# First attention by key in natural head order, last group's values in two halves

**Trace summary.** The page is one execution under the profiler, slowest core; times in us unless marked ns, Lnnn a source line. Parts: engine busy times, 40 slices in busy tenths (PEclk is TensorE's granted clock), DMA queues, the critical chain, the costliest instruction groups (busy, mean ns, idle before and its releaser), DMA issues.

```text
span 183.4 us, 2811 instructions; the slowest of 8 cores (180.3 to 183.4 us)
## 1 busy us (share of the span) xinstructions
PE 166.9 (91%) x1120; PEld 97.8 (53%) x1120; DVE 72.7 (40%) x185; ACT 50.8 (28%) x103; POOL 29.3 (16%) x50
## 2 busy tenths in 40 slices
PE   7998979889987999999999999987798898999993
PEld 2485758447542244444355444452466577389882
DVE  6346454512527950211011102105175515554864
ACT  2231242255003000502202211287603453154000
POOL 4660000000100031000000000002999500100000
PEclk9999999999576999999999999999999999999998
DMA  7898999999500000999999999970000000000000
GB/s 145 230 308 291 284 379 339 305 329 329 214 4 0 4 0 4 275 300 298 323 345 298 356 325 327 342 297 5 5 0 0 4 0 4 0 0 5 0 29 29
DMA packets 4337, 30.88 MB, mean 168 GB/s; under 512 B 666, under 2 KB 932, under 8 KB 2148
## 3 DMA queue, kind: packets, MB, share of 16 engines
q1 hardware_dynamic: 4304, 30.69, 52.6%
q10 hardware_dynamic: 20, 0.01, 0.0%
HBM read 30.43 MB, written 0.26 MB: 167 GB/s over the span
## 4 chain that ended last, share of the span: by engine, by line
PE 70%; DVE 10%; DMA 8%; ACT 7%; issue 2%; SPq 1%; ACTq 0%; POOLq 0%; POOL 0%; DVEq 0%
PE ps L996 13%; PE ps L1089 10%; PE ps L713 7%; DMA wso_s<-in_ws_out 7%; PE ps L1020 5%; PE ps L699 5%; PE ps L720 4%; PE ps L815 4%; PE ps L802 3%; PE ps L861 3%; ACT probs L379 2%; PE ps L973 2%; PE ps L872 2%; PE ps L1007 2%; DVE top L599 2%
## 5 line engine op out<-in xcount | busy, mean ns | idle before, releaser
L699 PE MATMUL ps<-zerosb 128*128 128x512 bf16 x95 | 30.9, 456 | 3.6 <-DVE zerosb L523 1.0
L996 PE MATMUL ps<-gu_s,qk 128*64 128x512 f32 x128 | 30.5, 600 | 0.0
L379 ACT ACTIVATE probs<-ps 128x512 f32<-128x512 f32 (+1 forms) x32 | 15.5, 545 | 20.6 <-PE ps L720 20.6
L699 PEld LDWEIGHTS ps<-zerosb 128*128 128x128 bf16 x95 | 9.2, 113 | 19.2 <-issue 5.8
L623 DVE TENSOR_TENSOR probs<-probs,ps 128x512 f32<-128x512 f32 x8 | 5.5, 688 | 34.2 <-PE ps L996 32.7
L294 POOL TENSOR_SCALAR rs<-mv 128x2 f32<-128x2 f32 x4 | 0.8, 191 | 108.8 <-DVE mv L477 108.8
L1020 PE MATMUL ps<-wd_s,probs 128*64 128x256 f32 x128 | 15.2, 381 | 0.0
L996 PEld LDWEIGHTS ps<-gu_s,qk 128*64 128x64 f32 x128 | 8.3, 136 | 12.4 <-issue 11.7
L428 ACT ACTIVATE probs<-ps 128x512 f32<-128x512 f32 x8 | 4.8, 598 | 32.0 <-PE ps L996 32.0
L492 DVE TENSOR_REDUCE minus_max<-ps 128x4 f32<-128x1024 f32 x8 | 9.7, 1225 | 9.1 <-PE ps L713 9.1
L1020 PEld LDWEIGHTS ps<-wd_s,probs 128*64 128x64 f32 x128 | 8.9, 137 | 6.7 <-issue 3.1
(11 more groups left out here) (197 smaller groups left out, 251.3 us busy)
## 6 DMA issues: line engine op xcount, KB each, us to landing
gu_s<-in_gate_up SPq DMA_DIRECT2D x8, 2048.0 KB, 17.1
wd_s<-in_down SPq DMA_DIRECT2D x8, 1024.0 KB, 19.2
w_s<-in_w SPq DMA_DIRECT2D x1, 2048.0 KB, 14.2
wsi_s<-in_ws_in SPq DMA_DIRECT2D x1, 512.0 KB, 10.2
w_s<-in_w1s SPq DMA_DIRECT2D x1, 512.0 KB, 10.7
xs<-in_x SPq DMA_DIRECT2D x1, 256.0 KB, 3.2
wk_s<-in_wk SPq DMA_DIRECT2D x1, 256.0 KB, 4.2
ctxT_s<-in_ctxT SPq DMA_DIRECT2D x1, 256.0 KB, 5.5
```

Source lines behind the costliest of these rows:

```text
L379: act.activation(probs[g % 2][:, h, 0:width], bank(B_BANKS[m])[:, 0:width], ACT.Exp).then_inc(a["p_ok"], 1)
L699: pe.matmul(bank(b).rearrange("p (a b) -> p a b", a=4), zerosb[:], bcast(zerosb[:], 1, 4), start=True, stop=True, skip_group_check=True)
L996: last = pe.matmul(bank(banks[j % 2])[64 * e:64 * e + 64, :], xin[:, d, 2 * pair + e, :], gu_s[j % GU_SLOTS][:, w, e, d, :], start=(d == 0 ...
```

**Starting point.**

- time, median of 3 runs: 183.95 us (182.51 to 184.57)
- the profiled execution's own time: 185.15 us
- its span, slowest core (core 1): 183.4 us
- spans of the 8 cores: 180.3 to 183.4 us
- mean granted TensorE clock: 0.969 to 0.981 on cores 0 to 3, 0.989 to 0.991 on cores 4 to 7
- TensorE busy: 166.9 us (91%)
- VectorE busy: 72.7 us (40%)
- ScalarE busy: 50.8 us (28%)
- GpSimd busy: 29.3 us (16%)
- TensorE's share of the chain that ended last: 70%

**Reference program.**

```python
# x, ctx: (8, 256, 256); 16 heads of width 16
x = x + tanh(g_xattn[0]) * attention0(layernorm(x), ctx, ctx, mask)   # projections Wq, Wk, Wv with biases, key mask
x = x + tanh(g_ffn[0])   * expert_choice_ffn(layernorm(x))            # 8 experts, each takes its best 64 tokens
x = x + tanh(g_xattn[1]) * attention1(layernorm(x), ctx, ctx)         # no projections, causal
x = x + tanh(g_ffn[1])   * shared_and_routed_ffn(layernorm(x))        # top 2 of 8

# either attention, for each head:
scores = q @ k.T / 4;  p = softmax(scores);  o = p @ v
```

**Modification.** The order of the heads by key becomes a table by layer: 0 to 15 in the first attention, the old order in the second. In both, the last group's values are computed in the form of the other groups, in halves of two heads, copied by ScalarE and turned; `values_by_query` goes.

```diff
--- before.py
+++ after.py
@@ -51,7 +51,7 @@
 V_BANK = VM
 TURNED_Q = (4, 5, 6, VM)
 
-B_HEADS = (2, 3, 0, 1, 6, 7, 4, 5, 8, 9, 10, 11, 12, 13, 14, 15)
+B_HEADS = (tuple(range(NH)), (2, 3, 0, 1, 6, 7, 4, 5, 8, 9, 10, 11, 12, 13, 14, 15))
 B_BANKS = (4, 5, 6, 4, 5, 6, 4, 5, 6, 4, 5, 0, 1, 2, 6, 3)
 OUT = (4, 4, 5, 0)
 OUT_FREE = (10, 10, 11, 12)
@@ -368,17 +368,18 @@
             def exponentials(layer):
 
                 a, width = A[layer], (2 * S, S + P)[layer]
-                for m, n in enumerate(B_HEADS):
+                for m, n in enumerate(B_HEADS[layer]):
                     g, h = divmod(n, GH)
                     act.wait_ge(a["b_ps"], m + 1)
                     if g >= 2:
                         act.wait_ge(a["pv_ps"], g - 1)
                     elif layer and m == 0:
-                        act.wait_ge(A[0]["o_ps"], NG)
+                        act.wait_ge(A[0]["pv_ps"], NG)
                         act.wait_ge(gatedT_ps, TT)
                     act.activation(probs[g % 2][:, h, 0:width], bank(B_BANKS[m])[:, 0:width], ACT.Exp).then_inc(a["p_ok"], 1)
                     if m in VALUES_COPIED:
                         take_values(layer, VALUES_COPIED.index(m))
+                take_values(layer, NG - 1)
 
             def take_values(layer, g):
                 a = A[layer]
@@ -605,7 +606,7 @@
 
             dve.wait_ge(pos_ps, 1)
             chain.then(dve.tensor_tensor(slot[:], bank(4)[:, 0:TT * NE].rearrange("p (t e) -> p t e", t=TT), sel[:], ALU.mult))
-            dve.wait_ge(A[0]["o_ps"], NG)
+            dve.wait_ge(A[0]["pv_ps"], NG)
             for e0, e1_ in ((0, 2), (2, NE)):
                 for t in range(TT):
                     dve.tensor_tensor(onehot[:, t, e0:e1_, :], bcast(slot_no[:], 1, e1_ - e0), bcast(slot[:, t, e0:e1_], 2, CAP),
@@ -715,7 +716,7 @@
 
             def score_by_key(layer, m, t):
 
-                n = B_HEADS[m]
+                n = B_HEADS[layer][m]
                 j, g, lo = HW * (n % GH), n // GH, layer * t * P
                 return pe.matmul(bank(B_BANKS[m])[:, t * S:t * S + S - lo], k_t[layer][j:j + HW, g, t * P:(t + 1) * P],
                                  q_t[j:j + HW, g, lo:S], start=(layer == 0), stop=True, skip_group_check=True)
@@ -748,7 +749,7 @@
                     bank_is_free(layer, keyed[0])
                     keep_warm(warm, B_BANKS[keyed[0]])
                 for m in keyed:
-                    pe.wait_ge(a["qm_ok"], B_HEADS[m] // GH + 1)
+                    pe.wait_ge(a["qm_ok"], B_HEADS[layer][m] // GH + 1)
                     bank_is_free(layer, m)
                 heads = [2 * p + i for p in pairs for i in range(2)]
                 for t in range(TT * layer):
@@ -784,39 +785,26 @@
                                         minus_max[g % 2][:, t, :, :].rearrange("p h w -> p (h w)"), ident[:])
                 last.then_inc(a["mm_ps"], 1)
 
-            def values(layer, g):
+            def values(layer, g, heads=(0, 1, 2, 3)):
                 a = A[layer]
                 if layer:
                     pe.wait_ge(a["v_in"], 1)
                 elif g == 0:
                     pe.wait_ge(v_ok, 1)
                     pe.wait_ge(const_pool, N_CONST_V)
-                pe.wait_ge(a["p_ok"], GH * (g + 1))
+                pe.wait_ge(a["p_ok"], GH * g + heads[-1] + 1)
                 if g == 0:
                     pe.wait_ge(a["qm_ok"], 3)
                 else:
                     pe.wait_ge(a["ot_ok"], g)
                 for t in range(TT):
                     lo = layer * t * P
-                    for hh in range(GH):
+                    for hh in heads:
                         last = pe.matmul(bank(VM)[32 * hh:32 * hh + 32, lo:S], v_aug[layer][:, t, GH * g + hh, :],
                                          probs[g % 2][:, hh, t * S:t * S + S - lo], start=(t == 0), stop=(t == TT - 1),
                                          skip_group_check=True)
-                last.then_inc(a["pv_ps"], 1)
-
-            def values_by_query(layer, h):
-
-                a, n = A[layer], GH * (NG - 1) + h
-                pe.wait_ge(a["p_ok"], n + 1)
-                for t in range(TT):
-                    tiles = range(t + 1 if layer else TT)
-                    for k in tiles:
-                        first = k * S + (t - layer * k) * P
-                        last = pe.matmul(bank(OUT[-1])[:, t * P + HW * h:t * P + HW * (h + 1)],
-                                         probs[(NG - 1) % 2][:, h, first:first + P], v_aug[layer][:, k, n, :],
-                                         start=(h == 0 and t == 0 and k == 0), stop=(k == tiles[-1]), skip_group_check=True)
-                if h == GH - 1:
-                    last.then_inc(a["o_ps"], 1)
+                if heads[-1] == GH - 1:
+                    last.then_inc(a["pv_ps"], 1)
 
             def turn_output(layer, g):
                 a = A[layer]
@@ -844,10 +832,10 @@
             def last_groups(layer):
 
                 values(layer, 2)
-                for h in range(GH - 1):
-                    values_by_query(layer, h)
+                values(layer, 3, (0, 1))
                 turn_output(layer, 2)
-                values_by_query(layer, GH - 1)
+                values(layer, 3, (2, 3))
+                turn_output(layer, 3)
 
             pe.wait_ge(zeros_ok, 1)
             keep_warm(WARM_START, 7)
@@ -930,6 +918,7 @@
 
             def warm_through_norm(layer, i):
 
+                pe.wait_ge(A[layer]["ot_ok"], NG)
                 keep_warm(WARM, VM)
                 for ready, n in ((A[layer]["x_ok"], len(OUT_PARTS)), (mv_ok[i], TT), (rs_ok[i], 1)):
                     pe.wait_ge(ready, n)
```

**After the run.** Change in run time: -1.4%.

The changed kernel took 181.42 us in the median of 6 executions, the lowest 180.15 us; the kernel before took 183.63 us (6 executions, 182.51 to 184.57). The ratio is 0.9857, with a 95% interval of 0.9817 to 0.9898: faster by 1.4%, 2.6 us of 183.6. Executions in which some cores ran at a lower clock for long (202.02 and 182.28 us here, mostly 195 us and more in the experiments) are left out of every ratio. The other four took 180.15, 180.51, 180.68 and 182.15 us, the last of them the profiled one.

The account below looks back on a forecast made before the run. TensorE was taken to bound most of the first attention, with VectorE's maxima and ScalarE's exponentials between its steps. Gains of 2.6 + 0.9 + 0.1 + 0.6 = 4.2 us gave 179.8 us, range 178.0 to 182.2 us.

Parts of the forecast that it names:

- the mechanism: First attention's steps: head pairs in the same two row groups take 2.00 us, pairs in different groups 1.14 us.
- the first term: First attention: the new head order shortens four steps, two by 0.86 us each, two by about 0.43 us; 2.6 us.
- The two terms for the new form of the last values: End of both attentions: last group's values as 32-partition products gain about 0.9 us in the first, 0.1 us in the second.
- The last values of the first attention, predicted to give 0.9 us: End of first attention: halves at 0.9 us each, plus copy and two transposes of some 0.9 us, replace 2.87 and 1.69 us.
- The second attention, predicted to gain 0.1 us: End of second attention: the new form of the last values gains about 0.1 us, as causality makes this attention cheaper.
- The clock, predicted to give 0.6 us: Warming through the norm: denser products keep the clock up on most cores, VectorE bounds 1.5 us earlier; counted 0.6 us.
- That all later stages move with the start: Everything behind the first attention and norm starts earlier by the whole gain, 4.2 us in sum.
- two of the four terms: The last values' new form: about 0.9 us in the first attention and about 0.1 us in the second.
- The rival of the prediction: Before the norm: idler TensorE halves the clock, 6 us of work double, about 186 us; slower by over 1% 0.04.

**Why the prediction was right about the steps and too high in its sum.**

Measured is a ratio of 0.9857 (0.9817 to 0.9898), 2.6 us, with 181.42 us in the median; predicted were 179.8 us, a gain of 4.2 us, with a range of 178.0 to 182.2 us. The direction, the mechanism and the first term held. The two terms for the new form of the last values did not, and what the clock is worth stays open.

**The main cause is the order of the heads.** In four steps of the first attention two heads by query and two by key shared their two row groups and ran one pair after the other, 2.00 us; in natural order they use all four groups and overlap, 1.14 us. The prediction took 0.86 us from two of these steps and 0.43 us from the other two, 2.6 us; the traces show 2.56 us from the first step to the third group's values (8.11 + 12.86 us before, 6.03 + 12.38 us after). With only two of the four steps reordered those two took 1.15 us, the other two stayed at 2.0 us, and 1.23 us were gained up to the projection of the values. With the order alone changed, the mean span over the cores was 177.8 us (two executions), that of the whole change 177.9 us (four) and that of the kernel before 180.0 us (four): in the mean of the cores the order is the whole gain. The Trainium skill, TensorE: Matmul & The Clock Gate, section "The mechanism" under the packing of small matmuls, says that weight loads overlap products in flight only where the row group differs; the 1.15 and 1.99 us of neighbouring steps of one kernel agree with that.

**The last values of the first attention, predicted to give 0.9 us, give nothing where the clock stays up.** This step was mis-sized. It put a half of two heads at 0.9 us; a half takes 1.06 us, the same as four heads together (1.07 us). With the 0.59 us that the first half waits for ScalarE's copy, which the sum didn't have, two halves, a copy and a turn come to as much as the products by query: from the third group's values to the output it is 5.01 us, and 4.93 us by query at full clock. With the new order and the last values by query, the way from the projection of the values to the copy of the norm was 21.8 or 21.9 us on the cores whose clock stayed up, and with the halves it was 21.8 to 22.0 us. In one piece behind the last exponential the way is 21.4 or 21.5 us, which shows that the halves lost what the form could have brought. The term also rested on 1.69 us for the last head, which was the length at half clock: at full clock that head takes 0.98 us, so 0.7 us of the expected gain belonged to the clock. Nor does the 0.9 us follow from the prediction's own figures: 2.87 + 1.69 us against 0.9 + 0.9 + 0.9 us would give 1.9 us.

**The second attention, predicted to gain 0.1 us, loses 0.35 us**, 31.0 to 31.35 us on every core. There causality spared the products by query a quarter of their number (24 instructions in place of 32), and each half is followed by a wait for ScalarE. With the old form put back in this attention alone it was 31.0 us again, and with the last values in one piece as well.

**The clock, predicted to give 0.6 us, behaved as forecast, but its worth in the time isn't settled.** After the products by query of the last group the granted clock fell in the norm, on six of eight cores before and on twelve of sixteen with the order alone, and stayed at 1.00 on all 24 traced cores whose last values came in halves. Where it is down throughout, the way through the norm is 23.7 us and not 21.8, 1.9 us. But with the new last values alone, in the old order, the time was that of before or a little above (ratio 1.0031, 0.9995 to 1.0067), and the mean span over the cores 180.9 us against 180.2 us, although the clock stayed up: the 0.35 us of the second attention stands against it, and the rest is not explained. The form alone doesn't decide it either: with two of the steps reordered and the old last values the clock fell on one core of eight, with the last values in one piece on three. What TensorE did before the fall were the products by query, 128 weight columns loaded for 32 moving ones, with the engine busy throughout; that these lower the clock is argued, not shown. The sum 2.56 - 0.35 = 2.2 us leaves about 0.4 us of the measured 2.6 us for the clock and chance.

**That all later stages move with the start is so only in part.** The expert layer keeps its 49.4 to 49.5 us on every core. Behind it ScalarE waits for the DMA of the last layer's weights before it copies q, and the stretch from the last gate or up product of the experts to that copy takes 11.5 to 13.0 us on the cores before and 11.5 to 12.0 us after. On the slowest core it was 12.8 us before and 12.0 us after. These 0.8 us of the profiled difference are chance as far as the traces show, as the wait also varies between the cores of one kernel.

**The measured time holds one thing that the prediction hadn't foreseen.** In the profiled execution of the changed kernel, 182.15 us, the cores of the first die ran the last layer at a clock of 0.81 and took 1.7 us longer for it than the other die. The three others in the ratio took 180.15 to 180.68 us, close to the prediction; that they came this near is in part luck, as two of the four terms failed. The same layer took 17.2 to 17.3 us with the new form in the old order and with the last values in one piece, so the change isn't shown to cause it. The Trainium skill, TensorE: Matmul & The Clock Gate, section "Seeing it yourself", names a peak-current limiter that holds a whole die at 13/16 of the clock when three or more of its cores run dense products. This trace agrees in level and extent, 0.81 on all four cores of one die, but the other die ran the same products at 1.00. In another execution, with two of the four steps reordered, the clock was 0.81 on two cores of either die and 1.00 on their other two, against the page's whole die.

The rival of the prediction, a clock that falls already before the norm and a time of 186 us, didn't occur: the stretch from the first step to the last values stands at 1.00 on all eight cores after.

**What to carry to other kernels.**

Where products with few contraction rows (32 here) are issued in turn, look at which row groups stand beside each other in the issue order, not only at their number: the same products took 1.14 or 2.00 us by the order of the heads alone. Splitting output columns into halves so as to start earlier pays only if a half is shorter than the whole; read that from the trace first, since here both took 1.06 us. And take durations for a term from a stretch whose clock is the one that will hold after the change, or the gain of the clock is counted in two terms. Before calling an earlier start passed on to the end, look for waits whose end does not move with it, such as those for weights that a DMA brings.

**What the runs showed of the hardware that was not expected.**

- Four products of two heads in 32-column output tiles (8 instructions) take 1.06 us, eight products of four heads (16 instructions) 1.07 us.
- A TensorE that the profile shows as busy throughout can still lose its clock. With the order of the heads alone changed, it went to 0.50 around the last products by query and stayed there for the 5.31 us of warming on core 0, with no gap in TensorE's busy time before or after the fall, while core 1 with the same program stayed at 1.00. Core 0 ended at 180.0 us, core 1 at 176.5 us; 1.9 us of that is the clock's.
- In one execution the four cores of one die ran a dense layer at 0.81, 18.9 to 19.0 us for a layer that takes 17.3 us. In another, with two of the four steps reordered, cores 2, 3, 6 and 7 stood at 0.81 from 68 to 70 us on and cores 0, 1, 4 and 5 of the same two dies at 1.00. So the low clock takes a pair of cores as well as a whole die.
- ScalarE's wait for the last layer's weights lengthens the way to the second attention by up to 1.5 us, on some cores and not on others, in every kernel traced here.
